# A Macaron block whose two mixture-of-experts FFNs go from all eight experts on every token to rows sorted by expert

**Profile.** The page is one execution under the profiler, slowest core; times in us unless marked ns, Lnnn a source line. Parts: engine busy times, 40 slices in busy tenths (PEclk is TensorE's granted clock), DMA queues, the critical chain, the costliest instruction groups (busy, mean ns, idle before and its releaser), DMA issues.

```text
span 488.8 us, 7686 instructions
## 1 busy us (share of the span) xinstructions
PE 458.8 (94%) x2125; PEld 366.7 (75%) x2125; DVE 422.4 (86%) x1187; ACT 302.4 (62%) x608; POOL 356.1 (73%) x281
## 2 busy tenths in 40 slices
PE   5989999899998999989998999989989989899996
PEld 5768788688786877867886788767868768688884
DVE  3999899888998899978999789998988998888964
ACT  6555667556675656736576565766746757646553
POOL 3487877768787778858778687785866866768773
PEclk9799999899999999989999999999989999899999
DMA  8400000000000001000010001000010000010100
GB/s 256 115 1 23 1 23 2 2 22 1 23 0 23 0 1 43 0 23 0 6 38 0 23 0 44 2 2 23 1 46 0 1 25 0 3 44 3 44 23 21
DMA packets 14626, 11.11 MB, mean 23 GB/s; under 512 B 1320, under 2 KB 12552, under 8 KB 14600
## 3 DMA queue, kind: packets, MB, share of 16 engines
q1 hardware_dynamic: 14312, 10.80, 7.6%
q10 hardware_dynamic: 288, 0.00, 0.0%
HBM read 8.46 MB, written 2.34 MB: 22 GB/s over the span
## 4 chain that ended last, share of the span: by engine, by line
PE 61%; DVE 29%; issue 5%; DMA 1%; ACT 1%; POOL 1%; DVEq 0%; SPq 0%; ACTq 0%
DVE hidden_lo L714 7%; PE gate_ps L827 6%; PE up_ps L829 6%; PE gate_ps L829 6%; PE up_ps L828 6%; PE up_ps L827 6%; PE gate_ps L828 6%; PE down_ps L827 6%; PE down_ps L829 6%; PE down_ps L828 6%; DVE hidden L788 6%; DVE state L752 2%; DVE top_sum L685 2%; DVE z_lo L769 2%; DVE top_prob L689 2%
## 5 line engine op out<-in xcount | busy, mean ns | idle before, releaser
L477 POOL TENSOR_TENSOR hidden<-hidden,gates 128x512 f32<-128x512 f32 x176 | 284.7, 1627 | 99.2 <-DVE hidden L788 93.2
L599 ACT ACTIVATE silu<-gate_ps 128x512 f32<-128x512 f32 x176 | 105.1, 597 | 106.2 <-PE gate_ps L829 103.4
L788 DVE TENSOR_TENSOR hidden<-up_ps,silu 128x512 f32<-128x512 f32 x176 | 120.7, 686 | 33.5 <-PE up_ps L829 25.1
L714 DVE TENSOR_TENSOR hidden_lo<-hidden,hidden_hi 128x512 fp32r<-128x512 f32 x176 | 143.5, 816 | 0.2
L540 ACT ACTIVATE hidden_hi<-hidden 128x512 fp32r<-128x512 f32 x176 | 110.1, 626 | 3.7 <-POOL hidden L477 2.9
L827 PE MATMUL gate_ps<-xt_hi,gate_hi 128*128 128x512 f32 x176 | 77.7, 441 | 0.0
L827 PE MATMUL down_ps<-hidden_hi,down_hi 128*128 128x512 f32 x176 | 71.1, 404 | 3.1 <-DVE down_lo L708 2.3
L829 PE MATMUL up_ps<-xt_hi,up_lo 128*128 128x512 f32 x176 | 70.9, 403 | 0.0
L829 PE MATMUL gate_ps<-xt_hi,gate_lo 128*128 128x512 f32 x176 | 70.8, 402 | 0.0
L828 PE MATMUL up_ps<-xt_lo,up_hi 128*128 128x512 f32 x176 | 70.8, 402 | 0.0
L827 PE MATMUL up_ps<-xt_hi,up_hi 128*128 128x512 f32 x176 | 70.6, 401 | 0.0
(11 more groups left out here) (129 smaller groups left out, 628.7 us busy)
## 6 DMA issues: line engine op xcount, KB each, us to landing
gates<-gates_dram SPq DMA_DIRECT2D x15, 256.0 KB
x<-in_L_attn_x_dram SPq DMA_DIRECT2D x8, 256.0 KB, 6.9
out_dram<-x SPq DMA_DIRECT2D x7, 256.0 KB, 4.0
gate_raw<-in_L_ffn_w_g_dram SPq DMA_DIRECT2D x1, 704.0 KB, 6.0
up_raw<-in_L_ffn_w_u_dram SPq DMA_DIRECT2D x1, 704.0 KB, 7.5
down_raw<-in_L_ffn_w_d_dram SPq DMA_DIRECT2D x1, 704.0 KB, 8.7
out_dram<-x SPq DMA_DIRECT2D x2, 128.0 KB, 1.9
gates_dram<-gates_row SPq DMA_DIRECT2D x15, 16.0 KB, 1.4
```

The costliest lines, as they stand in the source:

```text
L477: nc.gpsimd.tensor_tensor(hidden[:, b, :], hidden[:, b, :], gates[odd][:], ALU.mult).then_inc(gated_done, 1)
L599: nc.scalar.activation(silu[:, (odd + b) % 2, :], gate_ps[(odd + b) % 2][:], ACT.Silu).then_inc(silu_done, 1)
L714: nc.vector.tensor_tensor(hidden_lo[:, b, :], hidden[:, b, :], hidden_hi[:, b, :].bitcast(F32), ALU.subtract).then_inc(hidden_lo_done, 1)
L788: nc.vector.tensor_tensor(hidden[:, b, :], up_ps[(odd + b) % 2][:], silu[:, (odd + b) % 2, :], ALU.mult).then_inc(product_done, 1)
```

**Old kernel.**

| what | value |
|---|---|
| time, median of 3 (lowest to highest) | 491.27 us (490.95 to 492.41) |
| span of the profiled execution | 488.8 us |
| PE busy | 458.8 us (94%), 2125 instructions |
| DVE busy | 422.4 us (86%), 1187 |
| POOL busy | 356.1 us (73%), 281 |
| ACT busy | 302.4 us (62%), 608 |
| DMA moved | 11.11 MB, mean 23 GB/s; 256 GB/s in the first 12 us |
| chain that ended last | PE 61%, DVE 29%, issue 5% |

**Task.**

```python
# x: (8, 512, 128) f32; 8 experts, 2 per token, 176 hidden columns each
def _L0_ffn_ref(x, w_gate, w_g, w_u, w_d):
    topk_scores, topk_idx = jax.lax.top_k(x @ w_gate, 2)
    topk_probs = jax.nn.softmax(topk_scores, axis=-1)
    gating = jnp.sum(jax.nn.one_hot(topk_idx, 8) * topk_probs[..., None], axis=-2)
    hidden = jax.nn.silu(jnp.einsum('bsd,edm->ebsm', x, w_g)) * jnp.einsum('bsd,edm->ebsm', x, w_u)
    expert_out = jnp.einsum('ebsm,emd->ebsd', hidden, w_d)
    return jnp.einsum('bse,ebsd->bsd', gating, expert_out)

x = x + 0.5 * _L0_ffn_ref(_layernorm(x), ...)
x = x + _L0_attn_ref(_layernorm(x), ...)   # value, query, gate, output products; a decaying scan over tokens
x = x + 0.5 * _L0_ffn_ref(_layernorm(x), ...)
```

**Modification.** An FFN becomes a routine over units of 4, 12 or 8 tiles of 128 tokens. The tokens' normalised rows are written twice (once for each chosen expert) to a buffer in DRAM, sorted by expert, each expert padded to whole tiles of 128 rows; the buffer is filled with zeros at the start. There are 2n+7 tiles ("visits") for a unit of n tiles, 184 in all. A visit loads its expert's number into a register of PE, multiplies 128 rows by that expert's gate and up columns, and by its down rows; results go to DRAM by a DMA issued on ACT and are gathered back, two rows a token, and combined on DVE. The fp32r splits are gone: all products are plain float32. Scatter and gather are indirect DMAs of 128 rows of 512 bytes, 256 in all, issued on POOL.

```diff
-FIRST_BLOCKS = 3
+BATCH = 4
+UNITS = ((0, (0,)), (0, (1, 2, 3)), (0, (4, 5)), (0, (6, 7)), (1, (0, 1)), (1, (2, 3)), (1, (4, 5)), (1, (6, 7)))
+BUFFERS = 4
+ROUTE_AT = (-60, -45, 0, 16, 68, 91, 112, 134)
+SCATTER_AT = (-40, -20, 14, 30, 82, 105, 126, 148)
+GATHER_AT = (24, 49, 72, 96, 119, 141, 165, 188)
+COMBINE_AT = (27, 52, 75, 99, 122, 144, 168, 190)
+ATTN_AT = (32, 57, 68, 79, 90, 101, 112, 123)
+FIRST, LAST = -64, 214
...
+    n_visits = [2 * n + EXPERTS - 1 for n in n_tiles]
...
+            def load_batch(n):                                    # SP
+                u, j, size = batches[n]
+                sp.wait_ge(scattered[u], 16 * 2 * n_tiles[u])
+                wait(sp, sort_t_done, n - 2)
+                sp.dma_start(sorted_x[n % 3][:, 0:size, :],
+                             x_sorted[u][j * P:(j + size) * P, :].rearrange("(s p) d -> p s d", p=P)).then_inc(
+                                 sort_loaded[n % 3], 16)
...
-                    nc.gpsimd.tensor_tensor(hidden[:, b, :], hidden[:, b, :], gates[odd][:],
-                                            ALU.mult).then_inc(gated_done, 1)
+            def scatter(u, i):                                    # POOL
+                r = first_row[u] + i
+                if i == 0:
+                    pool.wait_ge(rows_done, u + 1)
+                    if u < BUFFERS:
+                        pool.wait_ge(zeroed[u], 16)
+                    else:
+                        pool.wait_ge(sort_t_done, last_batch[u - BUFFERS] + 1)
+                for k in range(2):
+                    pool.indirect_dma_start(x_sorted[u], bass.IndirectOffsetOnAxis(ap=rows[:, r, k:k + 1], axis=0),
+                                            xn[:, r, :], None).then_inc(scattered[u], 16)
+            def gather(u, i):
+                r = first_row[u] + i
+                if i == 0:
+                    for slot in range(3):
+                        pool.wait_ge(stored_y[slot], 16 * sum(n % 3 == slot for n in range(last_batch[u] + 1)))
+                for k in range(2):
+                    pool.indirect_dma_start(gathered[:, r, k, :], None, y_sorted[u],
+                                            bass.IndirectOffsetOnAxis(ap=rows[:, r, k:k + 1], axis=0)).then_inc(
+                                                gather_done[i], 16)
...
+            for i in range(BUFFERS):                              # ACT
+                most = max(n_visits[i::BUFFERS])
+                act.dma_start(x_buffers[i].rearrange("(s p) d -> p s d", p=P),
+                              zeros[:].unsqueeze(1).broadcast_to([P, most, D])).then_inc(zeroed[i], 16)
...
-                nc.scalar.activation(hidden_hi[:, b, :], hidden[:, b, :], ACT.Copy).then_inc(hidden_hi_done, 1)
+            def visit_silu(v):
+                nc.scalar.activation(silu[v % 2][:], hid_ps[v % 2][:, 0:HIDDEN], ACT.Silu).then_inc(silu_done, 1)
+            def visit_copy(v):
+                nc.scalar.activation(hidden_t[v % 2][:], ht_ps[0:HALF, 0:2 * P],
+                                     ACT.Copy).then_inc(hidden_copied, 1)
+            def down_copy(n):
+                nc.scalar.activation(sorted_y[n % 3][:, 0:size, :].rearrange("p s d -> p (s d)"), down_ps[:, 0:size * P],
+                                     ACT.Copy).then_inc(down_copied, 1)
+                u, j, _ = batches[n]
+                act.wait_ge(down_copied, n + 1)
+                act.dma_start(y_sorted[u][j * P:(j + size) * P, :].rearrange("(s p) d -> p s d", p=P),
+                              sorted_y[n % 3][:, 0:size, :]).then_inc(stored_y[n % 3], 16)
...
-                nc.vector.tensor_tensor(hidden_lo[:, b, :], hidden[:, b, :], hidden_hi[:, b, :].bitcast(F32),
-                                        ALU.subtract).then_inc(hidden_lo_done, 1)
+            def visit_hidden(v):                                  # DVE
+                nc.vector.tensor_tensor(hidden[v % 2][:], hid_ps[v % 2][:, HIDDEN:2 * HIDDEN], silu[v % 2][:],
+                                        ALU.mult).then_inc(hidden_done, 1)
+            def combine(u, i):
+                dve.wait_ge(gather_done[i], 32 * (gathered_before(u, i) + 1))
+                nc.vector.scalar_tensor_tensor(tile, gathered[:, r, 0, :], half_prob[:, r, 0:1], tile, ALU.mult,
+                                               ALU.add).then_inc(half_added, 1)
...
-                nc.tensor.matmul(dst, w_hi, v_hi, start=start, stop=False)
-                nc.tensor.matmul(dst, w_hi, v_lo, start=False, stop=False)
-                return nc.tensor.matmul(dst, w_lo, v_hi, start=False, stop=stop)
+            def load_expert(v):                                   # PE
+                experts[v] = nc.values_load(expert_of[0:1, v:v + 1], engines=(PE_ENGINE,), min_val=0, max_val=EXPERTS - 1,
+                                            skip_runtime_bounds_check_because="it is a count of experts, at most the last")
+            def visit_gate_up(v):
+                pe.wait_ge(sort_copied, batch_of[v] + 1)
+                wait(pe, hidden_done, v - 1)
+                nc.tensor.matmul(hid_ps[v % 2][:, 0:2 * HIDDEN],
+                                 sorted_t[batch_of[v] % 2][:, place_of[v] * P:(place_of[v] + 1) * P],
+                                 w_gate_up[:].rearrange("p e m -> p (e m)")[:, bass.ds(experts[v] * (2 * HIDDEN), 2 * HIDDEN)],
+                                 start=True, stop=True).then_inc(hid_done, 1)
+            def visit_transpose(v):
+                pe.wait_ge(hidden_done, v + 1)
+                wait(pe, hidden_copied, v)
+                for half in range(2):
+                    last = nc.tensor.transpose(ht_ps[0:HALF, half * P:(half + 1) * P],
+                                               hidden[v % 2][:, half * HALF:(half + 1) * HALF], ident[:])
+            def visit_down(v):
+                pe.wait_ge(hidden_copied, v + 1)
+                for half in range(2):
+                    last = nc.tensor.matmul(down_ps[:, place_of[v] * P:(place_of[v] + 1) * P],
+                                            hidden_t[v % 2][:, half * P:(half + 1) * P],
+                                            w_down[:].rearrange("p e h d -> p (e h d)")[
+                                                :, bass.ds(experts[v] * (2 * D) + half * D, D)],
+                                            start=half == 0, stop=half == 1)
...
+            for v in range(FIRST, LAST):
+                if 0 <= v < VISITS:
+                    visit_gate_up(v)
+                    if v + 1 < VISITS and unit_of[v + 1] == unit_of[v]:
+                        load_expert(v + 1)
+                if 0 <= v - 1 < VISITS:
+                    visit_transpose(v - 1)
+                if 0 <= v - 2 < VISITS:
+                    visit_down(v - 2)
```

More of the change, by code:

```diff
@@ L180, in macaron_kernel @@
[L180 to L190, removed]
@@ new lines, in macaron_kernel @@
+        first_of_scan = {n: sb(f"first_of_scan{n}", [P, EXPERTS, n]) for n in sorted(set(n_tiles))}
+        warm = sb("warm", [P, 4])
+        zeros = sb("zeros", [P, D])
+        bn = sb("bn", [P, ROWS, 6])
+        mv = sb("mv", [P, ROWS, 2])
+        ve = sb("ve", [P, ROWS])
+        rstd = sb("rstd", [P, ROWS])
+        xn = sb("xn", [P, ROWS, D])
+        xn_t = sb("xn_t", [P, MOST * P])
+        scores = sb("scores", [P, ROWS, EXPERTS])
+        top_scores = sb("top_scores", [P, ROWS, 8])
@@ new lines, in macaron_kernel @@
+        ends = sb("ends", [P, EXPERTS])
+        begins = sb("begins", [P, EXPERTS])
+        row_of = sb("row_of", [P, EXPERTS, MOST])
+        row_top = sb("row_top", [P, MOST, 2, EXPERTS])
+        rows = sb("rows", [P, ROWS, 2], U32)
+        passed = sb("passed", [1, 2 * MOST + EXPERTS - 1, EXPERTS])
+        passed_sum = sb("passed_sum", [1, 2 * MOST + EXPERTS - 1])
+        expert_of = sb("expert_of", [1, VISITS], I32)
+        gathered = sb("gathered", [P, ROWS, 2, D])
+        sorted_x = [sb(f"sorted_x{i}", [P, BATCH, D]) for i in range(3)]
@@ new lines, in macaron_kernel @@
+        sorted_t = [sb(f"sorted_t{i}", [P, BATCH * P]) for i in range(2)]
+        silu = [sb(f"silu{i}", [P, HIDDEN]) for i in range(2)]
+        hidden = [sb(f"hidden{i}", [P, HIDDEN]) for i in range(2)]
+        hidden_t = [sb(f"hidden_t{i}", [HALF, 2 * P]) for i in range(2)]
+        sorted_y = [sb(f"sorted_y{i}", [P, BATCH, D]) for i in range(3)]
+        a_bn = sb("a_bn", [P, GROUPS, TILES, 6])
+        a_mv = sb("a_mv", [P, GROUPS, TILES, 2])
+        a_ve = sb("a_ve", [P, GROUPS, TILES])
@@ L232, in macaron_kernel @@
         z = sb("z", [P, TOKENS])
[L233 to L239, removed]
+        hid_ps = [bank(f"hid_ps{i}") for i in range(2)]
+        sort_ps = bank("sort_ps")
+        ht_ps = bank("ht_ps")
         down_ps = bank("down_ps")
@@ L325, in macaron_kernel @@
+        gather_done = [sem(f"gather_done{i}") for i in range(MOST)]
+        half_added = sem("half_added")
+        added = sem("added")
+        a_bn_done = sem("a_bn_done")
```

(132 more changed lines are left out.)

1099 lines of the change are left out of this document (470 added, 629 removed).

**Effect.** The kernel now needs 24.3% more time.

| | before | after |
|---|---|---|
| time, median (lowest to highest) | 491.27 us (490.95 to 492.41) | 610.58 us (608.56 to 611.93) |
| span of the profiled execution | 488.8 us | 606.7 us |
| PE busy / idle in the span | 458.8 / 30.0 us | 383.5 / 223.2 us |
| DVE, ACT, POOL busy | 422.4, 302.4, 356.1 us | 247.0, 199.1, 293.2 us |

The ratio is 1.243 (95% interval 1.239 to 1.246): 24% slower. Every engine is busy for less time than before. The span grows by 117.9 us all the same, since PE's idle time grows by 193.2 us and its busy time falls by only 75.3 us.

A forecast was written before the change was run, and what follows sets the result against it. The prediction took PE and POOL to bound the kernel at about 1.85 us a visit each, 2.1 us expected: 184 visits 386 us, plus front 35 and tail 25, gave 446 us, range 380 to 530 us.

The forecast's parts named there:

- The terms before the overlap: Busy times forecast per engine: PE some 340 us, DVE about 265 us, POOL 340 us.
- 1.5 us of PE for a visit: PE per visit: gate and up 0.63 us, down 0.46 us, three transposes at 0.13 us; 275 us in all.
- the forecast had 340: POOL's load: 256 indirect DMAs at 1.2 us each and 32 powers, together 340 us.
- it had 340: PE's load: visits 275 us, retention layer about 42 us, router 20 us; some 340 us.
- the 1.2 us: POOL's time for each indirect DMA, a guess near the 1.0 us of its smallest power.
- the 0.33 us for DVE's product: DVE's 184 products of 176 columns, roughly 0.33 us each, from 686 ns for 512 columns.
- 2.1 us a visit: Pace of visits, above PE's and POOL's 1.85 us for DVE's lumps, two-deep hidden banks and PE's register loads.
- the 386 us forecast: All visits together: 184 at 2.1 us each.
- small lumps on DVE: DVE's steps come in lumps, one reason given for expecting 2.1 us a visit instead of 1.85 us.
- The front: Ahead of the first visit: loads, 6.5 MB of zeros at some 256 GB/s, serial routing, unit 0's scatter; about 35 us.
- The tail: Behind the last visit: sixteen gathers, the combining and the store; about 25 us.
- The rival that I named: POOL at 1.6 us an indirect DMA: 410 us, 442 with powers, about 515 us in all; slower had chance 0.30.

**Why the prediction was wrong.**

It said 446 us (380 to 530), a faster kernel; the kernel takes 610.58 us.

**The main cause.** POOL issues 256 indirect DMAs, one each 1.26 us, in blocks of 8 to 24 (10 to 30 us). What POOL owes the others, the powers for the normalisation and the last scatter ahead of a load, comes late by its place in POOL's order: one power of 1.67 us, whose input was ready at 74.72 us, started at 100.01, when the block of scatters was done. PE, whose order mixes routing and visits, then stood still for 26.57 us. Without any of the indirect DMAs the kernel took 464.72 us, 146 us less, and with half of them 495.13 us. That order counts and not only load was shown by moving the powers of two units forward, behind the 12th and the 16th scatter of the block of 24 before them, with nothing left out: 579.01 us, 32 us less. With all powers taken off POOL it took 539.6 us, 71 us less, of which the powers' own time is 43. How the whole of the 146 us divides between order, sheer load and the waiting for the rows to land, no run shows. It was not PE: with half of its products the kernel still took 601.46 us.

**The terms before the overlap were nearly right.** I had estimated 1.5 us of PE for a visit; where nothing waits, visits follow at 1.26 us, with the register load in them. PE in the changed kernel, between two starts of L812:

```profile
128.69 0.76 PE L812 MATMUL hid_ps<-w_gate_up,sorted_t 128*128 x2
129.28 0.38 PE L821 MATMUL ht_ps<-ident,hidden 128*88 128x128 f32 x2
129.50 0.61 PE L832 MATMUL down_ps<-w_down,hidden_t 88*128 x4
129.95 0.76 PE L812 MATMUL hid_ps<-w_gate_up,sorted_t 128*128 x2
```

The 352 columns of gate and up take 0.59 us from start to start (I had 0.63), two transposes and down 0.67 us (I had 0.26 and 0.46). The third transpose, of the sorted rows, comes on top in batches of four; with the 0.13 us that I gave it a visit is 1.4 us. DVE is busy for 247.0 us (I had 265), and an indirect DMA holds POOL for 1.26 us (I had guessed 1.2). So POOL's load, 323 us of DMAs and 43 of powers, is 366 us where the forecast had 340. PE is busy for 383.5 us where it had 340; without the indirect DMAs, at a granted clock of 0.966 of full speed in place of 0.865, it is busy for 358.2 us. Two of the terms were luck as much as working: the 1.2 us was a guess, and the 0.33 us for DVE's product (measured 0.337) doesn't follow from 686 ns for 512 columns, which in proportion gives 0.24.

**The step that failed: 2.1 us a visit, from "PE and POOL both need about 1.85 us".** It took the two loads of equal size as if they ran side by side with a small loss. The measured pace is 2.73 us: 502.0 us for the visits, 116 us more than the 386 us forecast. Without the indirect DMAs it is 2.06 us, so 2.1 us was the pace with POOL's queue empty. The front adds 36 us to the miss and the tail 8, which makes the 160 us between the sum of 446 us and the span of 606.7. I had looked for small lumps on DVE and had not asked what stands behind a block of 16 or 24 DMAs on POOL, though the places in the diff (unit 1 is scattered at -20 to -15, and the power of unit 2 comes at 1 in the same order) showed it.

**The front: 35 us forecast, 71.4 us to the first visit.** The 6.5 MB of zeros at 256 GB/s are 25 us, which leaves 10 for the routing and the scatter of unit 0. The bytes were about right: issuing the four fills held ACT for 25.50 us, with the DMA engines full. Two things were missed. The decay, a sigmoid that the retention layer needs, stood behind the fills on ACT, and all of DVE behind the decay, so DVE's first statistics started at 28.77 us: with the fills issued on SP they started at 4.82 us, the front took 52.0 us and the kernel 583.67 us. And from these statistics to DVE's first product it is a chain of 42.6 us: the routing of unit 0 (its row numbers are there at 42.07 us), the power of unit 1, which POOL has ahead of the first scatter (49.51 us), the eight scatters (10.2 us), the load, and the routing of unit 1, three groups, which stands ahead of visit 0 in PE's order. What the order alone costs in this chain, no run shows.

**The tail: 25 us forecast, 33.3 us measured.** Sixteen gathers from 578.88 us to 598.60 us are 19.7 us. Ahead of them lie the last products and the store, behind them the landing, the combining and the store of the result. With eight gathers the tail was 24.6 us, with none 12.8 us.

**The rival that I named had the right engine and the wrong mechanism.** "1.6 us an indirect DMA" gave 515 us by load (its own terms, 442, 35 and 25, add up to 502). The DMA costs 1.26 us, and POOL is full only within its blocks: 293.2 us busy and 73.6 us of gaps of 0.3 us between DMAs are 60% of the span of 606.7, and for 61.8 us it stood waiting itself, for stored results to gather.

What stays open: in the kernel without indirect DMAs PE is still idle for 104.4 us of 462.6; 48.7 us of it lie in the first 60 us, and no run took the rest apart. That kernel leaves work out and is only 5% faster than the one before. With the fills moved as well it might take some 440 us, an estimate from the 25 us of span that moving them saved in the whole kernel; by this a better order alone had about a tenth to gain over the kernel before. Fills on SP and early powers were not run together, and a kernel with powers on POOL but blocks of one or two scatters was not tried.

**What to carry to other kernels.**

When two engines come out with like loads, ask first what each owes the other and what stands ahead of it in the queue: a short instruction that others wait for, behind a block of 24 DMAs of 1.26 us, can cost the block and not its own time. Put such an instruction ahead of the block, or on another engine, before you count the load. A bulk fill that nobody needs yet should not be issued by an engine that owes the first result: here issuing it held ACT for 25.50 us. And a wait belongs right ahead of the instruction that needs it: DVE waited for the decay ahead of its first statistics, though only the retention layer's scan reads it.

**What the runs showed of the hardware.**

- An indirect DMA of 128 rows of 512 bytes held POOL for 0.96 us and 0.30 us more ahead of the next, for scatter and gather alike.
- Issuing large plain DMAs isn't free for the queue that does it: four fills of 1.5 to 2.0 MB took 25.50 us on ACT beside SP's loads, 17.38 us on SP behind them. The DMA engines were full meanwhile (a mean share of 0.95 and 1.15 as the profile has it, 289 and 347 GB/s, in the first two rows below; 0.99 and 270 GB/s on SP from 19 to 37 us), so whether the issuing by itself takes so long or waits for the engines is not shown.
- POOL's power takes longer with more columns: 1.04 us for 128x4, 1.65 us for 128x8, 2.27 us for 128x12.
- The granted clock of PE was low in and after its long waits, but not at the start: in the changed kernel it was 0.74 from 60 to 104 us, where PE was busy for 11.9 us, and 0.50 from 580 us on, where it did nothing. The first matmuls after the stall run at the lower of the two levels, 1.2 GHz (794 ns for what takes 462 ns at 2.4 GHz). Yet from 0 to 28 us the rows have 1.00, though PE had done nothing. Of the 144 us that the span lost without indirect DMAs, 25 us were PE's busy time (383.5 to 358.2), with the same matmuls to run. The Trainium skill, page "TensorE: Matmul & The Clock Gate", section "What's actually happening", says that the gate sets PE's clock by how busy PE has been recently. The trace agrees later on, with 0.50 of full speed at the end, where PE did nothing, and 1.00 from 120 to 130 us, where it was busy for 9.61 us; the 1.00 of the first 28 us does not fit. These stretches of the changed kernel (us, length, busy us of each engine, then the granted clock, DMA share, GB/s):

```profile
0.00:15.00 15.00, 0.00 (x0) 0.00 (x0) 0.17 (x1) 0.00 (x0) 2.10 (x20) 1.00 0.95 289
15.00:28.00 13.00, 0.00 (x0) 0.00 (x0) 0.00 (x0) 1.03 (x1) 0.00 (x0) 1.00 1.15 347
120.00:130.00 10.00, 9.61 (x64) 7.49 (x64) 5.87 (x24) 5.52 (x17) 2.95 (x3) 1.00 0.41 120
580.00:606.00 26.00, 0.00 (x0) 0.00 (x0) 5.63 (x16) 0.00 (x0) 14.15 (x15) 0.50 0.23 61
60.00:104.00 44.00, 11.91 (x47) 8.90 (x48) 12.52 (x80) 3.50 (x9) 27.02 (x26) 0.74 0.21 66
```
